# Routing moved into the experts' turns, three projection banks in the first attention, and a gather in column groups

## What was changed

Three edits are made together.

1. In the front the one-hot picks become the weights (128 x 32) and the tokens the moving data, four batch elements in the four column groups of one bank; the result is copied, transposed and copied again. The token sum no longer comes from the gather: the gate's logits are three more rows a batch element of the score product, whose weights are placed by GpSimd, and VectorE sums them.
2. In the first attention the projections take turns over three PSUM banks instead of two, and the scores over two instead of three.
3. The routing phase is gone. Each turn of the experts turns its own rows, makes the logits and the weights, and turns the weights, one turn ahead where it can; VectorE's nine steps are spread over the units of a turn, ScalarE takes the exponentials at a turn's end. The last rows' normalization at the end of the second attention moves into the phase of the experts, on GpSimd, beside the first turns. The loops over the turns are written out instead of run by a register.

```diff
@@ -157,8 +166,8 @@
         count = ph.sb("count", [B, T])
         place = ph.sb("place", [B, T])
         placeT = ph.sb("placeT", [128, 2 * B])
-        onehot = ph.sb("onehot", [128, 2 * B, KEEP + 1])
-        token_sum = ph.sb("token_sum", [C, B])
+        onehot = ph.sb("onehot", [128, 2 * B, KEEP])
+        sel_rows = ph.sb("sel_rows", [128, 4, C])
         g16 = ph.sb("g16", [B, 3])
...
@@ -223,11 +233,25 @@
             def _(pool):
                 nc.gpsimd.memset(eps[:], LN_EPS)
                 nc.gpsimd.memset(halfneg[:], -0.5).then_inc(const, 1)
-                nc.gpsimd.memset(onehot[:, :, KEEP:KEEP + 1], 1.0).then_inc(const, 1)
+                nc.gpsimd.memset(w_rows[:], 0.0).then_inc(const, 1)
+                nc.gpsimd.memset(gate_sum[:], 0.0)
                 nc.gpsimd.memset(ones16[:], 1.0).then_inc(const, 1)
                 nc.gpsimd.memset(g["kv_scale"][0:96, :], 1.0).then_inc(const, 1)
                 pool.wait_ge(const, 4)
+
+                def place_rows():
+
+                    pool.wait_ge(imp_loaded, 16)
+                    places = flat(w_rows[:])
+                    for a in range(4):
+                        first = 0 if a == 0 else GATE_ROW + B * (a - 1)
+                        step = GATE_ROW + 3 * B + 1
+                        last = nc.gpsimd.tensor_copy(places[:, first:first + step * (B - 1) + 1:step], w_row[:, a:a + 1].to_broadcast([C, B]))
+                    last.then_inc(imp_placed, 1)
+
                 for n in range(CHUNKS):
...
@@ -283,12 +307,16 @@
                 nc.vector.tensor_tensor_scan(count[:], kept[:], kept[:], 0.0, ALU.add, ALU.max).then_inc(s_place, 1)
                 dve.wait_ge(s_place, 2)
                 nc.vector.tensor_tensor(place[:], count[:], kept[:], ALU.mult).then_inc(s_place, 1)
+                dve.wait_ge(const, 4)
+                nc.vector.reduce_sum(gate_sum[GATE_ROW:GATE_ROW + 3 * B, :], psS[GATE_ROW:GATE_ROW + 3 * B, :], AX.X).then_inc(s_parts, 1)
+                dve.wait_ge(s_parts, 1)
+                dve.wait_ge(sel_loaded, 16 * 5)
+                nc.vector.tensor_scalar(gate_part[:], gate_sel[:, 0:3], gate_sum[:], None, ALU.mult).then_inc(s_parts, 1)
                 dve.wait_ge(s_psP, 1)
                 nc.vector.tensor_copy(placeT[:], psP).then_inc(s_placeT, 1)
                 dve.wait_ge(s_placeT, 1)
-                dve.wait_ge(sel_loaded, 16 * 5)
                 wide = [128, 2 * B, KEEP]
-                nc.vector.tensor_tensor(onehot[:, :, 0:KEEP], number[:].unsqueeze(1).to_broadcast(wide),
+                nc.vector.tensor_tensor(onehot[:], number[:].unsqueeze(1).to_broadcast(wide),
                                         placeT[:].unsqueeze(2).to_broadcast(wide), ALU.is_equal).then_inc(s_onehot, 1)
 
                 def rotate(k):
...
@@ -337,11 +365,10 @@
                 act.wait_ge(q_loaded, 16)
                 wq3 = g["w_q"][:, 0:3].rearrange("p a g m -> p (a g m)")
                 nc.scalar.activation(wq3, wq3, ACT.Copy, scale=gq[:])
-                for q in range(2):
-                    act.wait_ge(s_psX, q + 1)
-                    rows = psX[:, q].rearrange("p (b k) -> p b k", b=8)
-                    nc.scalar.copy(g["sel"][:, 8 * q:8 * q + 8, :], rows[:, :, 0:KEEP])
-                    nc.scalar.copy(token_sum[:, 8 * q:8 * q + 8], rows[:, :, KEEP]).then_inc(s_sel, 1)
+                act.wait_ge(s_psX, 1)
+                nc.scalar.copy(flat(sel_rows[:]), psX).then_inc(s_sel, 1)
+                act.wait_ge(s_psX, 2)
+                nc.scalar.copy(flat(g["sel"][:]), psXT).then_inc(s_sel, 1)
...
@@ -409,15 +437,21 @@
                 keep_streaming(1)
                 pe.wait_ge(s_onehot, 1)
                 pe.wait_ge(const, 4)
-                for q in range(2):
-                    for b in range(8):
-                        for h in range(2):
-                            last = nc.tensor.matmul(psX[:, q, (KEEP + 1) * b:(KEEP + 1) * b + KEEP + 1], xn[:, 2 * (8 * q + b) + h, :],
-                                                    onehot[:, B * h + 8 * q + b, :], start=h == 0, stop=h == 1, skip_group_check=True)
-                    last.then_inc(s_psX, 1)
+                for q in range(4):
+                    for h in range(2):
+                        for j in range(4):
+                            b = 4 * q + j
+                            last = nc.tensor.matmul(psX[32 * j:32 * j + 32, C * q:C * q + C], onehot[:, B * h + b, :], xn[:, 2 * b + h, :],
+                                                    start=h == 0, stop=h == 1, skip_group_check=True)
+                last.then_inc(s_psX, 1)
+                pe.wait_ge(s_sel, 1)
+                for q in range(4):
+                    last = nc.tensor.transpose(psXT[:, 128 * q:128 * q + 128], sel_rows[:, q, :], ident[:])
+                last.then_inc(s_psX, 1)
+                pe.wait_ge(sel_loaded, 16 * 5)
+                pe.wait_ge(s_parts, 2)
+                nc.tensor.matmul(psG[0:B, 0:3], gate_sel[:, 3:3 + B], gate_part[:], start=True, stop=True).then_inc(s_psG, 1)
                 pe.wait_ge(s_sel, 2)
-                nc.tensor.matmul(psG[0:B, 0:3], token_sum[:], w_gate[:], start=True, stop=True).then_inc(s_psG, 1)
-                pe.wait_ge(sel_loaded, 16 * 5)
                 pe.wait_ge(wts_done, 2)
                 pe.wait_ge(s_placeT, 1)
...
@@ -531,7 +565,7 @@
         return [n for n in plan.get(s, []) if n in self.order]
 
     def bank(self, n):
-        return (self.start + self.order[n]) % 2
+        return (self.starts + self.order[n]) % 3
 
     def full(self, n):
 
@@ -543,7 +577,7 @@
 
     def last_in_bank(self, n):
 
-        at = self.order[n] - 2
+        at = self.order[n] - 3
         if at >= 0:
             return next(m for m, i in self.order.items() if i == at), self
         if self.mode == "first":
...
@@ -641,10 +675,10 @@
         yrstd = ph.sb("yrstd", [128, 2])
         y = ph.sb("y", [128, 2 * C])
         yn = ph.sb("yn", [128, 2, C])
-        psS = ph.ps("psS", [128, 3, 512])
+        psS = ph.ps("psS", [128, 2, 512])
         psT = ph.ps("psT", [128, 2, 512])
         psO = ph.ps("psO", [128, 2, T])
-        psM = ph.ps("psM", [128, 2, 512])
+        psM = ph.ps("psM", [128, 3, 512])
 
...
@@ -931,7 +965,7 @@
                             w = 512 // n_
                             dve.wait_ge(scores_full, t.unit(s))
                             for i in range(n_):
-                                nc.vector.tensor_tensor_reduce(p[:, s % P_RING, w * i:w * i + w], psS[:, s % 3, w * i:w * i + w],
+                                nc.vector.tensor_tensor_reduce(p[:, s % P_RING, w * i:w * i + w], psS[:, s % 2, w * i:w * i + w],
                                                                mask[:, 256 - w:256], -1.0, FLT_MAX, ALU.add, ALU.min, nm[:, s % P_RING, i:i + 1]).then_inc(max_ready, 1)
                         if t.stage(s, 1):
                             u, of = t.stage(s, 1)
@@ -1158,14 +1192,14 @@
                     last.then_inc(misc_full, 1)
 
                 def scores(u, t):
-                    k, r = u // 6, u % 3
+                    k, r = u // 6, u % 2
                     bank = psS[:, r, :]
                     if u == 0:
                         pe.wait_ge(k1_ready, t.b + 1)
                     if u % 12 == 0:
                         pe.wait_ge(q_loaded[u // 12], 16 * Q_DMAS * (t.b + 1))
                         pe.wait_ge(k_loaded[u // 12], 16 * K_DMAS * (t.b + 1))
-                    pe.wait_ge(max_ready, t.segments(u, SEGMENTS_OF[KIND[u % 6 - 3]], 3))
+                    pe.wait_ge(max_ready, t.segments(u, SEGMENTS_OF[KIND[u % 6 - 2]], 2))
                     if KIND[u % 6] == "hi":
                         (j,) = HEADS[u % 6]
                         head = 1 + 4 * j + k
...
@@ -1815,14 +1847,14 @@
                                 last = nc.gpsimd.tensor_tensor(pv, pv, rz[:, r, i::2].unsqueeze(2).to_broadcast([128, 2, at.stop - at.start]),
                                                                ALU.mult)
                             last.then_inc(norm_ready, 1)
-                        if "y" in t.tasks(s):
+                        if "y" in t.tasks(s) and t.attends:
                             pool.wait_ge(s_mv, t.b)
                             nc.gpsimd.tensor_tensor(var[:], mv[:, :, 1], eps[:], ALU.add).then_inc(s_var, 1)
                             pool.wait_ge(s_var, t.b)
                             nc.gpsimd.tensor_tensor(rstd[:], var[:], halfneg[:], ALU.pow).then_inc(s_rstd, 1)
-                        if s == SCALE and t.follows:
+                        if s == SCALE and t.follows and t.attends:
                             scale_y(t.b - 1)
-                        if s == ADD and t.follows:
+                        if s == ADD and t.follows and t.attends:
                             add_y(t.b - 1)
...
@@ -1858,8 +1890,6 @@
                     last.then_inc(r_xn, 1)
 
                 turns(pool, body)
-                power(N_TURNS - 1)
```

(219 more changed lines are left out.)

184 lines of the change are left out of this document (51 added, 133 removed).

## The program it belongs to

```python
def _forward(x, ...):                       # layer 0 attention, B=16, T=256, C=128, 16 heads
    nq = _rms(x @ w_cq, g_qnorm)
    q = concat(nq @ w_dq_nope, rope(nq @ w_dq_rope))
    gate = softmax((x @ w_gate).mean(axis=1), axis=-1)
    ckv = _rms(x @ w_ckv, g_kvnorm)
    k1, v1 = (ckv @ w_dk_nope, rope(x @ w_krope) / N_HEAD), ckv @ w_dv
    scores = (x @ w_imp)[..., 0]
    _, idx = top_k(scores, KEEP)              # KEEP = 32
    sel = take_along_axis(x, sort(idx)[:, :, None], axis=1)
    ks, vs = sel @ w_selk, sel @ w_selv       # rope on ks
    kw, vw = x @ w_wink, x @ w_winv           # rope on kw
    a1, a2, a3 = attn(q, k1, v1, causal), attn(q, ks, vs), attn(q, kw, vw, causal)
    return (g[:, 0] * a1 + g[:, 1] * a2 + g[:, 2] * a3) @ w_proj
...
def _moe_forward(xt, ...):                  # layer 1 experts, 4096 tokens, E = 8, TOPK = 2
    scores = softmax(xt @ gate_w.T + gate_b)
    top_w, top_i = top_k(scores, TOPK)
    gate_dense = sum(one_hot(top_i, E) * top_w[..., None], axis=1)
    expert = (silu(xt @ w1e.T + b1e) * (xt @ w3e.T + b3e)) @ w2e.T + b2e      # for each e
    y = einsum('etd,te->td', outs, gate_dense)
    z = (silu(xt @ ws1.T + bs1) * (xt @ ws3.T + bs3)) @ ws2.T + bs2
    return y + z
...
x = x + ln(attn0(ln(x)));  x = x + ln(ffn0(ln(x)))
x = x + ln(attn1(ln(x)));  x = x + ln(moe(ln(x)))
```

## Where the time went without the edit

| what | value |
|---|---|
| time, median of 3 | 1802.3 us (1802.11 to 1803.55) |
| the profiled execution's own time | 1805.4 us |
| its span | 1803.2 us |
| TensorE matmul busy | 1638.0 us, 91% |
| VectorE busy | 1206.0 us, 67% |
| ScalarE busy | 1043.0 us, 58% |
| GpSimd busy | 845.5 us, 47% |
| TensorE busy from 200 to 600 us (first attention) | 390.77 of 400 us |
| TensorE busy from 1505 to 1570 us (end of second attention, routing) | 34.60 of 65 us |
| TensorE busy from 1570 to 1800 us (experts) | 223.09 of 230 us |

### One profiled run, no edit

The page is one execution under the profiler, slowest core; times in us unless marked ns, Lnnn a source line. Parts: engine busy times, 40 slices in busy tenths (PEclk is TensorE's granted clock), DMA queues, the critical chain, the costliest instruction groups (busy, mean ns, idle before and its releaser), DMA issues. The chain is left out here.

```text
span 1803.2 us, 36942 instructions
## 1 busy us (share of the span) xinstructions
PE 1638.0 (91%) x11330; PEld 1106.4 (61%) x11330; DVE 1206.0 (67%) x4978; ACT 1043.0 (58%) x3690; POOL 845.5 (47%) x953
## 2 busy tenths in 40 slices
PE   7789999999999999999999999787599985799997
PEld 4457666666666766666666666434377774466665
DVE  5467877788777777777878777613366663466665
ACT  2157777777777777777777777112576762222221
POOL 2446556556555655655655554202458886001011
PEclk9789999999999999999999999858589997899999
DMA  5432222222222222222212221642000000000000
GB/s 163 111 83 63 61 65 64 49 65 71 53 62 71 59 64 67 60 54 66 71 47 65 70 58 25 238 144 88 1 2 2 2 2 1 1 7 12 6 12 12
DMA packets 77861, 99.97 MB, mean 55 GB/s; under 512 B 27042, under 2 KB 35947, under 8 KB 77299
## 3 DMA queue, kind: packets, MB, share of 16 engines
q1 hardware_dynamic: 77298, 97.28, 20.2%
q10 hardware_dynamic: 384, 0.52, 0.1%
HBM read 32.06 MB, written 6.82 MB: 22 GB/s over the span
## 5 line engine op out<-in xcount | busy, mean ns | idle before, releaser
L1053 ACT ACTIVATE at_p<-at_p,at_nm 128x256 f32<-128x256 f32 (+1 forms) x1024 | 455.5, 448 | 207.7 <-DVE at_nm L934 207.6
L800 POOL TENSOR_TENSOR at_p<-at_p,at_rz 128x512 f32<-128x512 f32 x384 | 399.6, 1042 | 372.0 <-DVE at_rz L941 368.1
L1093 PE MATMUL at_psS<-at_kk,at_qT 128*128 128x512 f32 (+1 forms) x1024 | 403.5, 496 | 3.8 <-DVE at_kk L867 3.2
L934 DVE CUSTOM_DVE_ANT_0 at_p<-at_psS,at_e_mask 128x256 f32<-128x256 f32 (+1 forms) x1024 | 312.6, 352 | 100.2 <-PE at_psS L1093 98.2
L1185 PEld LDWEIGHTS at_psT<-main_ident,at_p 128*128 128x128 f32 x1536 | 186.9, 141 | 90.1 <-issue 55.5
L1185 PE MATMUL at_psT<-main_ident,at_p 128*128 128x128 f32 x1536 | 232.9, 274 | 2.0 <-POOL at_p L800 1.9
L1053 ACT ACTIVATION_READ_ACCUMULATOR at_p<-at_p,at_nm 128x1 f32 x1024 | 193.8, 189 | 0.0
L1093 PEld LDWEIGHTS at_psS<-at_kk,at_qT 128*128 128x128 f32 x1024 | 164.9, 191 | 28.3 <-issue 14.1
L2331 PE MATMUL moe_ps<-main_xT_all,moe_e_w 128*128 x320 | 147.7, 595 | 2.0 <-PEq L2386 2.0
L2242 ACT ACTIVATE moe_s<-moe_ps,moe_e_b 128x512 f32<-128x512 f32 x80 | 55.0, 688 | 155.1 <-PE moe_ps L2331 155.1
L1093 PE MATMUL at_psM<-at_nqT,l_w_q 96*128 96x256 f32 x512 | 134.7, 393 | 3.5 <-ACT at_kst L1002 2.9
(11 more groups left out here) (301 smaller groups left out, 3079.4 us busy)
## 6 DMA issues: line engine op xcount, KB each, us to landing
at_qT<-at_qst SPq DMA_DIRECT2D x504, 64.0 KB, 2.0
at_kk<-at_kst SPq DMA_DIRECT2D x384, 64.0 KB, 2.0
ffn_w<-w SPq DMA_DIRECT2D x16, 1024.0 KB, 8.9
ks_dram<-l_pT SPq DMA_DIRECT2D x12, 256.0 KB, 4.2
at_ksb<-ks_dram SPq DMA_DIRECT2D x16, 192.0 KB, 2.7
main_resid<-x SPq DMA_DIRECT2D x8, 256.0 KB, 6.0
out<-moe_out SPq DMA_DIRECT2D x8, 256.0 KB, 2.0
moe_e_w<-m_w SPq DMA_DIRECT2D x3, 640.0 KB
```

The costliest lines, as they stand in the source:

```text
L800: nc.gpsimd.tensor_tensor(pv, pv, rz[:, r, 0:n_].unsqueeze(2).to_broadcast([128, n_, 512 // n_]), ALU.mult).then_inc(norm_ready, 1)
L934: nc.vector.tensor_tensor_reduce(p[:, s % P_RING, w * i:w * i + w], psS[:, s % 3, w * i:w * i + w], mask[:, 256 - w:256], -1.0, FLT_MAX, A ...
L1053: last = nc.scalar.activation(seg, seg, ACT.Exp, bias=nm[:, r, i:i + 1], scale=-1.0, accum_out=z[:, r, i:i + 1])
L1093: return nc.tensor.matmul(out, lhsT, rhs, start=start, stop=stop, skip_group_check=True)
```

## A guess before measuring

TensorE was taken as the bound in the gather, the first attention and the experts' turns. Gains of 6 + 10 + 19 = 35 us from 1802.3 gave 1767 us, range 1754 to 1782.

## Timing with the edit

New time over old: 0.9713, so faster.

The changed kernel took 1750.01 us, median of four executions (1733.73 to 1764.16), against 1802.92 us before (1802.11 to 1812.2): ratio 0.9713, 95% interval 0.9651 to 0.9775. The ratio and its interval leave out the longest execution of the changed kernel, which counts as slow, being over 1.5% above that kernel's fastest. The executions of the changed kernel lie 30 us apart, and the profiled one is the longest of the four (1764.16 us), so the distance between the two profiled spans, 1803.2 - 1762.4 = 40.8 us, is less than that of the medians, 52.9 us. Both profiles have nearly the same mean granted clock, 0.939 before and 0.937 after, but not in the same stages.

The account below looks back on a forecast made before the run.

Parts of the forecast that it names:

- the price of the banks: First attention: a third projection bank removes most of a 14.7 us TensorE wait, two score banks may cost a little; gain 10 us.
- The gather: Gather of selected tokens: 64 passes fall from 11.03 to about 3.2 us, copy and transposes add about 2; gain 6 us.
- The routing: Between second attention and experts: routing moves into the experts' turns, which get longer; net gain 19 us.
- The gap in front of the first expert product: From the second attention's last output product to the first expert product: 47.8 us, about 6 remain, 42 leave.
- TensorE's extra products: Experts' turns: routing's transposes, logits and weight transposes add 2.25 us a turn, 18 us in eight.
- the low clock at the start: Start of the experts: a low clock after a gap costs 2 us.
- The exponentials of the first turn: Experts' first turn: another table is needed, 1.28 us a load, with VectorE waiting behind; costs 3 us.
- The case named as the strongest against a gain: First attention: TensorE waits for the maximum in all 384 units, 0.12 us each, 46 us; time 1813 us; slower 0.04.

## Looking back

### Why the forecast of 1767 us, a gain of 35 us in three terms, was too small

The changed kernel took 1750 us (median; 1734 to 1764), against 1803 before. The main cause of the gain is three separate savings, two of them larger than forecast: the third projection bank in the first attention, 18 us; the routing taken into the experts' turns, 19 us; and the gather in column groups, 8 us with 3 to 4 more behind it. Each was measured in a kernel that had that edit alone. The step that failed is the price of the banks, 10 us forecast and 18 measured. Lowest time against lowest, the whole change gave 50.6 us against the 35 forecast: 8 of the difference are the banks, and 7 are what the three edits give together beyond their sum (43.3 us).

**The gather: forecast 6 us, measured 8.4, and 3.4 behind it.** The step priced 64 passes in column groups at 0.04 to 0.06 us, 3.2 us in all. They took 1.96 us, 0.031 us each, which is 1.2 us less. The copies and transposes took 2.0 us, as allowed. The other 1.4 us are on the old side: these 8.4 us are against a kernel with the old gather on the same chip, whose gather took 11.76 us and not 11.03, and a copy and a small product behind it left the path too. What the step left out is the clock. In the trace of the kernel before TensorE's granted clock fell from 1.00 to 0.50 after 3.11 us of the gather, without a gap in it; a pass took about 0.11 us before that and 0.21 after, so about 4 of the 11.03 us are clock and not work (an estimate from these figures). In four traces with the old gather the clock fell 1.1 to 3.1 us into it, and from its start to the first key product it took 11.7 to 13.6 us; in four with the new one it stayed at 1.00 and that took 3.99. So the saving is 7.7 to 9.6 us by the trace that one compares with. Why the clock fell there is not shown. It also explains the work behind: the twelve key passes took 5.42 us at 1.00 instead of 7.17 at 0.75. That the forecast of 6 came near 8.4 is in part luck, as it priced the new passes too high and took the old ones for work at one clock. With the front's edit alone the lowest time fell by only 6.4 us, and its trace shows where the rest went: the stretch from the second attention to the experts ran at a lower granted clock (0.59 against 0.68) and took 54.0 us instead of 47.8. The changed kernel has only 6.3 us left of that stretch and can't lose it there, which accounts for 6 of the 7 us above the sum of the parts; that was not tested by itself. The Trainium skill, page "TensorEngine Tiling (Array Packing)", section "Performance Considerations", gives for a moving side of 32 columns the swap of stationary and moving operand with fourfold column tiling. This trace agrees: at the same clock of 1.00 a pass took about 0.11 us before (33 columns moving) and 0.031 after.

**The banks: forecast 10 us, measured 18. This is the term that was mis-sized.** With this edit alone the lowest time was 1762.7 us against 1780.9. The forecast saw a wait of 12.9 us in 14 turns, scaled it to 14.7, and took a third off, for a rest of the wait that would stay and for what two score banks might cost. That cost did not show: with two score banks and nothing else the kernel took 1780.73 us at its lowest against 1780.9, 15 turns took 961.8 us against 963.8, and TensorE never waited for a maximum. The forecast also dropped a second wait on the same banks, 3.6 us in the same 14 turns. With the third projection bank both vanish, a new wait of 6.8 us on the transposes' bank appears, and fifteen turns take 946.1 us. Over 14 turns, compared with two score banks alone, TensorE's idle time fell by 11.1 us and its busy time by 3.6, at a clock of 1.00 in both. So the waits, which were the forecast's mechanism, give about 12.7 us over 16 turns (an estimate, scaled from 14). The busy time was in no step, and what makes it up is not settled by these runs.

**The routing: forecast 19 us, measured 19.2, but by other parts.** The gap in front of the first expert product fell from 47.8 to 6.3 us (forecast 42 us less; measured 41.5). The experts became 22.3 us longer (forecast 23). Of the latter, TensorE's extra products were forecast at 18 and its busy time grew by 16.2 to 16.5 us. In that is the low clock at the start, forecast at 2 us without a row to show it: the first eight expert passes took 6.28 us and the next eight 3.60, so 2.7, and the extra products came to less than 14. The exponentials of the first turn were forecast at 3 us for the table loads; TensorE lost 1.23 us there. The largest wait had not been foreseen, so 19.2 against 19 is luck in its parts. The normalization of the last rows was moved onto GpSimd, and it stands in GpSimd's list before the small steps that finish the first turn. The timeline of the changed kernel:

```profile
1544.41 3.14 POOL L2189 TENSOR_SCALAR ffn_xn<-main_resid,moe_mv_r,moe_rstd_at 128x128 f32<-128x128 f32 x4
...
1547.79 1.03 POOL L2197 TENSOR_TENSOR moe_rstd<-moe_var,moe_halfneg 128x4 f32<-128x4 f32 x1
1548.86 1.11 DVE L2320 TENSOR_SCALAR moe_y<-moe_total,moe_mv,moe_rstd 128x128 f32<-128x128 f32 x4 [5.31 <-POOL moe_rstd L2197]
...
1551.72 1.07 PE L2377 MATMUL moe_psY<-moe_e_w,moe_hT 128*128 128x128 f32 x5 [4.33 <-DVE moe_hT L2351]
```

VectorE sits idle for 5.31 us until GpSimd has done with the last rows and then with the variance of the first turn, and TensorE idles 4.33 us for VectorE. That is once in a launch. GpSimd had itself sat idle for 40.84 us until VectorE made the moments of those rows, in the second turn. Whether another order on either engine would win it back wasn't tried.

**The case named as the strongest against a gain**, that with two score banks TensorE would wait for the maximum in each of 384 units, did not come up at all.

**The spread was not in the forecast.** Over all comparisons the executions of the kernel before lie 36 us apart (1781 to 1817) and those of the changed kernel 33 (1731 to 1764). A stage that the change doesn't touch, the expert stage of the first feed-forward block, takes 34 us when TensorE's granted clock is 1.00 and 48 to 54 us when it is 0.64 to 0.53. In the two profiled executions behind 1803 and 1750 us, all that lies between the two changed ends (the first feed-forward block and the second attention) took 373.1 us before and 389.7 after, at a clock of 0.84 and 0.77. In the comparison that gave 1803 and 1750 us all four executions of the kernel before took 1802 us or more, and its profile shows 48 us in that stage; those of the changed kernel lay between 1734 and 1764. That is a likely reason why the medians lie 52.9 us apart and the lowest times, in another comparison on one chip, 50.6.

So the time fell 4 us below the range. The bank term was taken at little more than half its size, and with 18 in its place the same sum gives 1759 us, inside the range. The rest is what the edits give together, the gather's clock, and a stage whose time moves by 20 us from one execution to the next, for which the range had no room.

### What to carry to other kernels

Before taking off a margin for a buffer that is given away, look for whoever would wait for it: here TensorE never waited on the score banks with three, their reader VectorE sat idle 98 us waiting for TensorE's scores, and the loss was nothing. Giving one away and nothing else is a cheap experiment that settles it. A wait that stands once a turn on one bank can have a smaller sibling on the same bank, as here 3.6 us beside 12.9; add them all up. Before scaling the time of a stretch, look whether its clock was one level throughout. When work is moved into another engine's list, ask what stands behind it there, as here two small steps behind a normalization of 3.1 us. When executions differ by more than the change is worth, compare stage with stage, and lowest with lowest where both kernels have enough executions.

### What the runs showed of the hardware

- TensorE's granted clock is at one of two levels, 1.00 and half of it (2.4 and 1.2 GHz), and a stage can stay at the lower level nearly all through although TensorE is busy: 48.15 of 54 us at a mean of 0.53. With eight unused products more in the gaps ahead of it the stage ran at 1.00, in 34 us; but it ran at 1.00 in three profiles without them too, once with a mean clock of 0.76 ahead of it, so what decides the level is not shown. The Trainium skill, page "TensorE: Matmul & The Clock Gate", section "What's actually happening", says that the default state is throttled and that activity releases the throttle. The run with the added products agrees; in the stage that was busy for 48.15 of 54 us the clock stayed at the lower level nearly all through all the same.
- The clock can fall in a stretch without a gap: in 64 passes of 33 moving columns, TensorE busy all the time, it fell from 1.00 to 0.50 after 3.11 us, and after 1.1 to 2.4 us in three other traces.
- A table load on ScalarE takes 1.28 us, and the switch costs no more than that here: the exponential ended at 1507.67 us, the load ran from 1507.69 and the next function began at 1508.98. All 17 loads of the experts' phase took 1.28 us. The Trainium skill, page "ScalarE: Activation LUTs", section "What ACT_TABLE_LOAD costs", puts a drain of about 1.38 us on top; in this trace there is none, and the measurement decides.
- At a granted clock of 1.00, passes with 32-column weights in four column groups took 0.031 us each with 128 columns moving (64 in 1.96 us), and passes with 128-column weights and 33 moving about 0.11 us (28 in 3.11 us). At 0.50 the latter took about 0.21 us (38 in 7.91 us).
